# Last stage split in two: gated y through W_out, then the attention, with weights in two rounded parts

**Trace summary.** How to read it: one execution, slowest core, us unless ns; L and a number is a source line. 1 busy time by engine, 2 the same in 40 slices (tenths; PEclk the granted TensorE clock), 3 DMA queues, 4 the chain that set the end, 5 groups by cost and what they waited for, 6 DMA issues and landing times. The chain is left out here.

```text
span 4208.1 us, 64724 instructions
## 1 busy us (share of the span) xinstructions
PE 3904.9 (93%) x21340; PEld 2042.1 (49%) x21340; DVE 2906.6 (69%) x3432; ACT 1273.2 (30%) x3418; POOL 1330.1 (32%) x1186
## 2 busy tenths in 40 slices
PE   8999995599999999999987999999999999999998
PEld 4555554433333323323325665556665655666654
DVE  5999998699999989999974444544444454444444
ACT  3666665111111111111113322333332233332223
POOL 2888887254445444545430000000000000000000
PEclk9999996699999999999999999999999999999999
DMA  3443444688978889879872122211122221112210
GB/s 127 148 161 145 158 148 148 139 189 185 194 169 176 186 165 196 175 171 188 186 192 77 61 71 71 71 45 47 51 71 71 71 71 41 51 51 71 71 41 21
DMA packets 267850, 491.14 MB, mean 117 GB/s; under 512 B 58448, under 2 KB 140992, under 8 KB 249600
## 3 DMA queue, kind: packets, MB, share of 16 engines
q1 hardware_dynamic: 223488, 403.00, 37.3%
q10 hardware_dynamic: 38912, 67.13, 6.3%
q0 software_dynamic: 5120, 16.78, 1.1%
HBM read 316.23 MB, written 170.52 MB: 116 GB/s over the span
## 5 line engine op out<-in xcount | busy, mean ns | idle before, releaser
L852 DVE CUSTOM_DVE_ANT_0 sc_state<-sc_state,sc_bx_ps,sc_kc 128x1024 f32<-128x1024 f32 x1024 | 1297.3, 1338 | 46.3 <-PE sc_bx_ps L778 45.1
L999 POOL DMA_DIRECT2D out<-ba_result x64 | 35.5, 555 | 1658.2 <-DVE ba_result L1317 1655.3
L804 PE MATMUL sc_y_ps<-sc_state,sc_c_cols 128*32 128x512 f32 x4088 | 551.2, 612 | 0.0
L1164 PE MATMUL ba_scores<-ba_wout,ba_z 128*128 128x512 f32 x1024 | 468.8, 604 | 12.5 <-DMA ba_wout<-in_Wout 8.4
L778 PE MATMUL sc_bx_ps<-sc_x_rows,sc_b_rows 48*128 48x512 bf16 x2048 | 404.4, 392 | 75.7 <-DMA sc_x_rows<-xparts 36.0
L252 PE MATMUL fr_xr_ps<-fr_xT,win 128*128 128x512 f32 x1024 | 463.6, 596 | 0.0
L778 PEld LDWEIGHTS sc_bx_ps<-sc_x_rows,sc_b_rows 48*128 48x128 bf16 x2048 | 98.3, 93 | 698.5 <-DVE sc_state L852 440.1
L1273 ACT ACTIVATE ba_z<-ba_scores,ba_less 128x128 f32<-128x128 f32 x1024 | 360.2, 416 | 61.8 <-DVE ba_less L1392 61.8
L884 ACT ACTIVATE sc_gate<-sc_gate_ps 128x512 f32<-128x512 f32 x128 | 76.6, 598 | 870.3 <-issue 634.1
L291 DVE SCALAR_TENSOR_TENSOR fr_conv<-fr_xr_ps,conv_w,fr_conv 128x508 f32<-128x508 f32 (+2 forms) x384 | 284.6, 741 | 74.9 <-ACT fr_conv L348 65.8
L252 PEld LDWEIGHTS fr_xr_ps<-fr_xT,win 128*128 128x128 f32 x1024 | 195.9, 191 | 211.7 <-issue 208.2
(11 more groups left out here) (175 smaller groups left out, 6067.2 us busy)
## 6 DMA issues: line engine op xcount, KB each, us to landing
sc_x_rows<-xparts SPq DMA_DIRECT2D x384, 256.0 KB, 9.0
xparts<-fr_parts SPq DMA_DIRECT2D x384, 128.0 KB, 1.7
dx<-fr_dx SPq DMA_DIRECT2D x64, 512.0 KB, 2.6
sc_dx<-dx SPq DMA_DIRECT2D x256, 128.0 KB, 11.3
gate<-sc_gate ACTq DMA_DIRECT2D x128, 256.0 KB, 10.0
y<-sc_y ACTq DMA_DIRECT2D x256, 128.0 KB, 6.9
ba_y<-y SPq DMA_DIRECT2D x64, 512.0 KB, 5.3
ba_gate<-gate SPq DMA_DIRECT2D x128, 256.0 KB, 6.4
```

What stands on the lines that cost most here:

```text
L804: mm = pe.matmul(y_ps[t // 4][rows, :], c_cols[:, at_par, g, t], state[:, t % 2, g, dh * 512:(dh + 1) * 512], start=t % 4 == 0, stop=t % 4 ...
L852: op = nc.vector._custom_dve(bass.dve_ops.TENSOR_ADD_SAT, out=state[:, t % 2, g], in0=state[:, 1 - t % 2, g], in1=bx_ps[g][:], s0=kc[:, pa ...
L1164: return pe.matmul(scores[:, b].rearrange("p i t -> p (i t)"), z[:, c, b * S:(b + 1) * S], wout[:, c], start=c == 0, stop=c == DC - 1)
```

**Old kernel.**

| | before |
|---|---|
| median of 3 runs | 4211.09 us (4207.79 to 4211.3) |
| the profiled execution's own time | 4209.92 us |
| its span | 4208.1 us |
| TensorE matmul busy | 3904.9 us (93%) |
| VectorE busy | 2906.6 us (69%) |
| ScalarE busy | 1273.2 us (30%) |
| GpSimd busy | 1330.1 us (32%) |
| HBM read / written | 316.23 / 170.52 MB |
| first W_out product starts at | 2199.9 us |

**Reference program.**

```python
# S=128, D=512, DI=1024, 64 batch rows, 16 heads of 32
# layer 0: conv, silu, layer norm, projections, scan over S (earlier stages)
y = ys + D * xn
x = x + (y * silu(gate)) @ W_out.T
# layer 1; s1, s2 = halves of cond
t = layernorm(x * s1)
q, k = (t @ Wq.T) * q_dc, (t @ Wk.T) * k_dc
v_flat = (t @ Wv.T) * v_dc * s2
attn = softmax(q k^T / sqrt(32)) per head
out = (attn v) @ Ww.T * w_dc
skip = v_flat @ Wu.T * u_dc
return x + out + skip
```

**Modification.**

`back` becomes two stages with a barrier between them. `merge` turns y, gates it, splits `z` and W_out each in two rounded parts, accumulates three terms for each chunk, adds x and stores the sum x2 in device memory; meanwhile GpSimd splits the five attention weights. `attention` reads x2 back twice, once to normalise and once to add. All its weight products have three rounded terms, and W_u's and W_w's come out with time on the partitions, so that no result is turned. Coefficients of v, u and w are now rows, written by `merge` and read back by broadcasting transfers. GpSimd adds x2 and the two halves. The probabilities and their sums have two buffers. The semaphores of `front` are released at the scan's start.

```diff
-def back(nc, d, k):
+def merge(nc, d, k):
+        w_high = m.sb("w_high", [P, DC, D], F32R)
+        w_raw, w_low = m.twice("w_raw", "w_low", [P, DC, D])
+        y = m.sb("y", [P, 2, 4, 4 * P])
+        gate = m.sb("gate", [P, 4, 2, 4 * S])
...
+        # sync: y in halves of 1 MB, gate in pairs of chunks
+            def step(q):
+                pair_of_x(q, 0)
+                pair_of_x(q, 1)
...
+                if not is_last(q):
+                    gates(q + 1, 0)
+                    half_of_y(q + 1, 0)
+                    gates(q + 1, 1)
+                    gates(q + 1, 2)
+                    half_of_y(q + 1, 1)
+                    gates(q + 1, 3)
...
+            def products(q, c):
...
+                for b in range(4):
...
+                    pe.matmul(sums[b][:], z_high[:, c % 4, cols], w_high[:, c], start=c == 0, stop=False)
+                    pe.matmul(sums[b][:], z_low[:, c % 4, cols], w_high[:, c], start=False, stop=False)
+                    mm = pe.matmul(sums[b][:], z_high[:, c % 4, cols], w_low[:, c], start=False, stop=c == DC - 1)
...
+                for c in range(DC):
+                    if c < DC - 2:
+                        turn(q, c + 2)
+                    elif not is_last(q):
+                        turn(q + 1, c + 2 - DC)
+                    products(q, c)
...
+            def rest(q, c):   # vector; scalar makes z_high
+                dv.wait_ge(z_high_ready, DC * q + c + 1)
+                nc.vector.tensor_tensor(z_low[:, c % 4], z[:, c % 4], z_high[:, c % 4].bitcast(F32), ALU.subtract).then_inc(s["z_split"], 1)
...
+def attention(nc, d, k):
+        probs = m.sb("probs", [P, 2, 4, 4 * S])
...
+            def u_product(q, b):
...
+                split_products(main[(0, 1, 1, 1)[b]][:], lambda part, i: (vT_high, vT_low)[part][:, i, cols], lambda part, i: wu[part][:, i], "u_ready")
...
+            def w_product(q, b, last=False):
+                pe.wait_ge(s["o_low"], 4 * q + b + 1)
...
+                split_products(main[(0, 0, 0, 1)[b]][:], lambda part, i: (o_high, o_low)[part][:, i], lambda part, i: ww[part][:, i], "w_ready")
...
+            # tensor, one quad (before, after: the quad before or after exists)
+                q_chunk(q, 0)
+                q_chunk(q, 1)
+                if before:
+                    w_product(q - 1, 2)
+                q_chunk(q, 2)
+                q_chunk(q, 3)
+                if before:
+                    turn_probs(q - 1, 3)
+                    mix(q - 1, 3)
+                k_chunk(q, 0)
+                k_chunk(q, 1)
+                if before:
+                    w_product(q - 1, 3)
+                k_chunk(q, 2)
+                k_chunk(q, 3)
+                score(q, 0)
+                v_rows(q, 0)
+                v_rows(q, 1)
+                turn_v(q, 0)
+                v_rows(q, 2)
+                turn_v(q, 1)
+                score(q, 1)
+                v_rows(q, 3)
+                turn_v(q, 2)
+                turn_v(q, 3)
+                u_product(q, 0)
+                turn_probs(q, 0)
+                mix(q, 0)
+                u_product(q, 1)
+                score(q, 2)
+                if after:
+                    turn_norm(q + 1, 0)
+                w_product(q, 0)
+                turn_probs(q, 1)
+                mix(q, 1)
+                u_product(q, 2)
+                if after:
+                    turn_norm(q + 1, 1)
+                w_product(q, 1)
+                score(q, 3)
+                if after:
+                    turn_norm(q + 1, 2)
+                turn_probs(q, 2)
+                mix(q, 2)
+                if after:
+                    turn_norm(q + 1, 3)
+                u_product(q, 3)
...
+            # scalar, second half of one quad
+                exponents(q, 0, range(4))
+                v_high(q, 0)
+                v_high(q, 1)
+                exponents(q, 1, (0, 1))
+                v_high(q, 2)
+                v_high(q, 3)
+                copy_probs(q, 0)
+                exponents(q, 1, (2,))
+                out_high(q, 0)
+                exponents(q, 1, (3,))
+                if after:
+                    norm_high(q + 1, 0)
+                exponents(q, 2, (0,))
+                copy_probs(q, 1)
+                exponents(q, 2, (1,))
+                out_high(q, 1)
+                if after:
+                    norm_high(q + 1, 1)
+                exponents(q, 2, (2, 3))
+                if after:
+                    norm_high(q + 1, 2)
+                exponents(q, 3, (0,))
+                copy_probs(q, 2)
+                out_high(q, 2)
...
-        back(nc, d, k)
+        for name in ("Wv", "Wq", "Wk", "Wu", "Ww"):
+            k[name] = (m.sb(name + "_high", [P, KC, D], F32R), *m.twice(name + "_raw", name + "_low", [P, KC, D]))
+        merge(nc, d, k)
+        attention(nc, d, k)
```

More of the change, by code:

```diff
@@ L631, in _, with scan @@
             sp.wait_ge(chunk_out, 16 * NPASS)
-def scan(nc, d, k):
+def scan(nc, d, k, of_front):
     with ExitStack() as ctx:
@@ new lines, in merge @@
+        m = Memory(nc, ctx, "me_")
+        w_high = m.sb("w_high", [P, DC, D], F32R)
+        w_raw, w_low = m.twice("w_raw", "w_low", [P, DC, D])
+        y = m.sb("y", [P, 2, 4, 4 * P])
+        gate = m.sb("gate", [P, 4, 2, 4 * S])
+        z = m.sb("z", [P, 4, 4 * S])
+        z_high, z_low = (m.sb(n, [P, 4, 4 * S], F32R) for n in ("z_high", "z_low"))
+        x_in, x2 = (m.sb(n, [P, 2, 2, D]) for n in ("x_in", "x2"))
+        rows = m.sb("rows", [NB, 3, D])
+        side = [m.ps(f"side{i}", [P, 4, S]) for i in range(2)]
@@ new lines, in merge @@
+        sums = [m.ps(f"sums{b}", [P, D]) for b in range(4)]
+        names = """wout_loaded wout_high wout_low weights_loaded weight_high weight_low yT_ready z_ready z_split sum_ready x2_done
+            rows_ready rows_copied rows_out scale_kept""".split()
+        s = {n: m.sem(n) for n in names}
+        y_loaded, x_loaded, x2_out = ([m.sem(f"{n}{i}") for i in range(2)] for n in ("y_loaded", "x_loaded", "x2_out"))
+        z_high_ready = m.sem("z_high_ready")
+        gate_loaded = [m.sem(f"gate_loaded{i}") for i in range(4)]
@@ new lines, in merge, with quads, is_last, _ @@
+        block = ctx.enter_context(nc.Block())
+        attention_weights = [(d[n], k[n]) for n in ("Wv", "Wq", "Wk", "Wu", "Ww")]
+        def quads(engine, step):
+            step(0)
+            step(1)
+            with engine.Fori(2, NQ - 1) as q:
+                step(q)
+            step(NQ - 1)
+        def is_last(q):
+            return isinstance(q, int) and q == NQ - 1
+        @block.sync
+        def _(sp):
+            def half_of_y(q, h):
+                reached(sp, s["yT_ready"], DC * q - DC + 4 * h + 4)
+                sp.dma_start(y[:, h], d["y"][bass.ds(4 * q, 4), :, 4 * P * h:4 * P * (h + 1)].rearrange("b t c -> t b c")).then_inc(y_loaded[h], 16)
+            def gates(q, u):
+                reached(sp, s["z_ready"], DC * q - DC + 2 * u + 2)
+                sp.dma_start(gate[:, u], d["gate"][bass.ds(q, 1), :, 2 * u:2 * u + 2].rearrange("o p c n -> (o p) c n")).then_inc(gate_loaded[u], 16)
+            def pair_of_x(q, v):
+                reached(sp, s["x2_done"], 4 * q - 4 + 2 * v + 2)
+                sp.dma_start(x_in[:, v], d["x"][bass.ds(4 * q + 2 * v, 2)].rearrange("b t c -> t b c")).then_inc(x_loaded[v], 16)
+            half_of_y(0, 0)
+            gates(0, 0)
+            sp.dma_start(w_raw[:], d["Wout"]).then_inc(s["wout_loaded"], 16)
+            gates(0, 1)
+            half_of_y(0, 1)
+            gates(0, 2)
+            gates(0, 3)
+            def step(q):
+                pair_of_x(q, 0)
+                pair_of_x(q, 1)
+                if isinstance(q, int) and q == 0:
+                    for src, (high, raw, low) in attention_weights:
+                        sp.dma_start(raw[:], src).then_inc(s["weights_loaded"], 16)
+                if not is_last(q):
[5 more added lines that the diff above has]
+                    gates(q + 1, 3)
+            quads(sp, step)
+            sp.wait_ge(s["rows_copied"], 1)
+            sp.dma_start(d["rows"].rearrange("k b c -> b k c"), rows[:]).then_inc(s["rows_out"], 16)
+            sp.wait_ge(s["rows_out"], 16)
@@ new lines, in _, with gated, add_x, step @@
+        @block.vector
+        def _(dv):
+            nc.vector.tensor_copy(k["scale_q"][:], k["scales"][:, 0]).then_inc(s["scale_kept"], 1)
+            def gated(q, c):
+                dv.wait_ge(gate_loaded[c // 2], 16 * q + 16)
+                dv.wait_ge(s["yT_ready"], DC * q + c + 1)
+                nc.vector.tensor_tensor(z[:, c % 4], side[c % 2][:].rearrange("p b t -> p (b t)"), gate[:, c // 2, c % 2], ALU.mult).then_inc(s["z_ready"], 1)
+            def rest(q, c):
+                dv.wait_ge(z_high_ready, DC * q + c + 1)
+                nc.vector.tensor_tensor(z_low[:, c % 4], z[:, c % 4], z_high[:, c % 4].bitcast(F32), ALU.subtract).then_inc(s["z_split"], 1)
+            def add_x(q, b):
```

(268 more changed lines are left out.)

565 lines of the change are left out of this document (237 added, 328 removed).

**Forecast.** TensorE was taken to bound the last stage: quads of 110.5 us against 126 save 248 us over sixteen, and fills, drains, the x2 reload and W_out's split give back about 45, for 4010 us, range 3950 to 4090.

**After the run.** The kernel now needs 1.5% less time.

The changed kernel takes 4146.83 us (median of 4 runs, 4143.79 to 4149.53) against 4210.45 us: 0.9847 of the time before, 95% interval 0.9834 to 0.9859. It is faster by 64 us; 4010 us had been forecast, with a range of 3950 to 4090, so the gain is a third of the forecast one and the time lies outside the range.

The account below looks back on a forecast made before the run.

Parts of the forecast that it names:

- a merge quad: Merge, per quad: 8 x 12 rounded products (21.8 us) and 8 sets of transposes at 0.44 us, 25.5, say 26.5 us.
- an attention quad: Attention, per quad: 20 rounded products (54.5 us), about 20 us of transposes, scores and mixes, 9 us of waits; 84 us together.
- fills, drains, reload, split of W_out: Last stage: two fills and drains, the reload of x2 and the split of W_out give back about 45 us.
- 126 us for the length of a quad before: Last stage before the change: one steady quad lasts 126 us, TensorE busy 121.31 of it; about sixteen make the stage.
- 13.1 us of work that the forecast itself took away: TensorE, per quad: 16 full-precision groups become rounded, saving 11.4 us; 16 result transposes go, eight of which take 0.87 us.
- 9 us of waits: Attention quad: 9 us added, as transposed probabilities go straight into the mix and ScalarE puts exponentials ahead of copies.
- TensorE bounds the stage, and rounded products are cheaper there: Last stage: TensorE busy 121.31 of 126 us; twelve rounded products take 2.72 us against 3.43 for eight full-precision instructions.
- Transfers as the risk of merge: Merge: 240 GB/s needed; at only 150 a quad takes 42 us, the time about 4255 us; chance of slower 0.04.

**Why the direction was right and the size wrong.**

The kernel became 64 us faster because the W_out product is made of rounded parts, in a stage where TensorE is busy 419 of 442 us: with that product alone back in full precision the kernel took 4223 us, 76 us more. That is the whole gain and 12 us on top, so all the rest of the change together, the rounded W_u and W_w products included, cost 12 us. The forecast of 4010 us missed by 137 us. By term, over sixteen quads:

| step of the forecast | forecast | measured | effect |
|---|---|---|---|
| a merge quad | 26.5 us | 25.5 us (8 chunks at 3.19) | -16 us |
| an attention quad | 84 us | 92.2 us | +131 us |
| fills, drains, reload, split of W_out | 45 us | 75 us | +30 us |

The last line is the 1958 us of both stages (2187 to 4145 us) less sixteen quads of each. The remaining 8 us or so are the start, which the forecast put at 2192 us and this count at 2187, and the rounding up of the forecast sum.

The forecast also took 126 us for the length of a quad before. From scores to scores a steady one took 122.4 us, and some 62 us of the stage (2187 to 4208 us, less sixteen of these) were its fill and end. The forecast time doesn't change by it, since sixteen times 126 us is that stage as a whole. But the saving was counted too high: 126 less 110.5 us is 15.5, more than the 13.1 us of work that the forecast itself took away (11.4 and 1.7), and that with 9 us of waits put in. Measured, a steady quad went from 122.4 us to 117.7 (25.5 and 92.2), 75 us over sixteen, and fills and end went from 62 to 75 us.

- **TensorE bounds the stage, and rounded products are cheaper there.** Right for merge. Twelve rounded products took 2.72 us for eight full-precision instructions' 3.43, in merge and in attention alike. In attention it stopped being the only bound: with 14.5 us of TensorE work taken from each quad (only one term of W_u's and W_w's products left) a quad became 3.4 us shorter, and the kernel took 4080 us for 4147.
- **Transfers as the risk of merge.** It did not come. Merge moved 245 GB/s at a DMA share of 0.68, near the 240 GB/s that the forecast asked for, and it followed TensorE's work when that was made longer.
- **84 us for an attention quad.** This is the step that failed. It was 74.5 us of work and 9 of waits, rounded up. The quad took 92.2: 77.6 us of work at full clock (measured in a kernel that differs only in ScalarE's order), 12.4 us of waits, and 2.2 us of lower clock, for which there was no term at all. Over sixteen quads that is 50 us for the work (transposes, scores and mixes kept TensorE busy for 23 us and not 20), 54 for the waits and 35 for the clock, less 8 of rounding. The forecast had named the mechanism of the longest wait, exponentials ahead of copies with the next maximum in front of them, but had priced all waits together at 9 us. That one wait is 4.30 us, 8.1 are in the others. With the copies placed ahead of those exponentials it is 0.30 us, a quad at full clock takes 86.0 us, and the kernel takes 4075 us, 72 less: that one place is over half of the miss. VectorE's queue (the maximum stood behind a normalisation, and that behind the scaling of a W_w product) is the smaller part of the wait, 1.2 us at most.
- **The clock.** After that wait TensorE ran at a granted clock of 0.50 for 5.3 us. With the copies placed first, two quads of one kernel with the same instructions took 86.0 us at clock 1.00 and 88.8 at 0.96; the wait was 4.0 us shorter there, and the quad at full clock 6.2. When the wait was filled with 3.6 us of products that nobody reads, the kernel became 29 us faster. The Trainium skill ("TensorE: Matmul & The Clock Gate", section "HAM oscillation — how this bites in real kernels") describes a loop in which each wait puts the engine back to half clock; the trace agrees for the wait of 4.30 us. A stretch at half clock came also where no wait reached 2 us (with the copies placed first), and no run shows why. Work taken away becomes idle time, and lowers the clock too. In the kernel with one term left, 14.5 us less work turned into 3.4 us of time, 3.8 us more of waits and 7.3 us more of lower clock.
- **The exponentials' accumulator** isn't part of the miss: without it ScalarE's busy time fell by 80 us in the steady part, and the kernel took 4149 us. The waits of a quad fell by 0.5 us and the lower clock took 0.6 more.
- **Fills.** Attention's first scores stand 49 us behind its start, after the barrier, the reload of x2 and the styles (TensorE idle for 14.83 us in one piece), and eight products that are the first quad's own work. From the last quad's first scores (4060 us) to the end it takes 85 us, with TensorE busy for 60. The forecast's 45 us for both stages were 30 too few. No run isolated the parts of this.

Attention itself gained nothing: a quad before took 122.4 us, of which W_out took 27.4 (8 times 3.43) and y's transposes 3.5 (4 times 0.87), so some 91.5 us belonged to attention, and it now takes 92.2, while its work fell by some 7.4 us (8 accumulations at 0.71 us, and 1.7 us of transposes). That 91.5 is worked out, not a row. TensorE waited for 5.2 us in a quad before, on average, and waits for 12.4 now. The change moved W_out's products out, put W_u's and W_w's products of a batch into its own quad and turned the probabilities at other places, and no run takes these apart.

**What to carry to other kernels.**

When a stage is split and its order changed, waits that were filled with other work may open, as here from 5.2 to 12.4 us a quad: list, for each long wait of the busiest engine, the whole queue of the engine that must end it, and not only the instruction that does. Measure a loop from one event to the same event in the next pass, and not by a window of round length. Cutting TensorE's work paid nearly in full in merge, where it had few waits; in attention, which had them, most of a cut came back as more waits and a lower clock. There the waits come first. A change in one engine's order was worth nearly as much here (72 us) as the rounded W_out product of a whole stage (76 us).

**What the runs showed of the hardware.**

- A VectorE multiplication with both inputs in SBUF (128x1024) takes 1.225 us, and up to 2.31 when it meets a 128x512 addition on GpSimd; with additions of one column it is 1.227 at most. In one instance of the changed kernel the GpSimd addition starts first, at 3366.97 us, and ends at 3368.23; the multiplication beside it is recorded from 3367.09 us and ends 1.09 us after the addition, nearly its full length alone. The Trainium skill ("SBUF — State Buffer", section "SBUF: two separate sides") says that the two engines share a port pair under an exclusive lock, so that the loser blocks for the whole instruction; the trace agrees.
- Half-clock stretches can settle in a loop: the kernel with ScalarE's copies placed ahead of the exponentials ran steady quads of 86.0 us up to about 3198 us, and of 88.7 to 88.8 from there on, with the same instructions. Why they begin at that quad is open.
- A 128x512 full-precision product takes two instructions at 0.429 us, 0.86 us; three rounded terms take 3 times 0.227, 0.68 us: a fifth less, with the correction terms paid for.
